# A graph block on one core: the symmetric cosines computed once, each unit's exponentials used for both directions

**Trace summary.** How to read it: one execution, slowest core, us unless ns; L and a number is a source line. 1 busy time by engine, 2 the same in 40 slices (tenths; PEclk the granted TensorE clock), 3 DMA queues, 4 the chain that set the end, 5 groups by cost and what they waited for, 6 DMA issues and landing times.

```text
span 1844.6 us, 44781 instructions
## 1 busy us (share of the span) xinstructions
PE 1826.4 (99%) x19602; PEld 1452.8 (79%) x19602; DVE 1240.1 (67%) x1495; ACT 1273.3 (69%) x1218; POOL 1223.8 (66%) x690
## 2 busy tenths in 40 slices
PE   7999999999999999999999999999999999999999
PEld 5777777777777777777777777777778888888888
DVE  8899998888997787778777877877775111011111
ACT  7989998888888889888988998898885000000000
POOL 7998999898988888888888888888871000000000
PEclk9999999999999999999999999999999999999999
DMA  9987877799978777677777777777438554545520
GB/s 148 162 141 103 102 111 120 95 113 121 108 107 101 107 103 102 95 92 104 93 101 100 106 103 100 110 96 113 112 109 292 200 176 176 180 166 197 192 103 12
DMA packets 196760, 229.38 MB, mean 124 GB/s; under 512 B 22484, under 2 KB 169940, under 8 KB 192468
## 3 DMA queue, kind: packets, MB, share of 16 engines
q0 software_dynamic: 141440, 67.12, 46.4%
q1 hardware_dynamic: 29700, 146.29, 21.7%
q10 hardware_dynamic: 25424, 13.11, 2.6%
HBM read 352.32 MB, written 75.50 MB: 232 GB/s over the span
## 4 chain that ended last, share of the span: by engine, by line
PE 96%; ACT 2%; DVE 1%; issue 1%; DMA 0%; ACTq 0%; DVEq 0%
PE cos_ps L1051 35%; PE cos_ps L1138 13%; PE top_ps L1097 12%; PE top_ps L1105 12%; PE top_ps L1099 12%; PE top_ps L1138 12%; ACT xe L570 1%; ACT ustage L566 1%; PE cos_ps L1112 0%; PE cos_ps L1027 0%; ACT asb L499 0%; DVE xe L913 0%; DVE ptmp L665 0%; DMA asb<-x_in 0%; ACT asb L480 0%
## 5 line engine op out<-in xcount | busy, mean ns | idle before, releaser
L423 POOL TENSOR_TENSOR ustage<-xe,ustage 128x1024 f16<-128x1024 f32 x512 | 1095.1, 2141 | 162.6 <-ACT xe L570 154.7
L913 DVE TENSOR_TENSOR xe<-cos_ps,arena 128x1024 f32<-128x1024 f32 x512 | 626.4, 1224 | 218.3 <-PE cos_ps L1051 132.9
L566 ACT ACTIVATE ustage<-xe,ebias,ab 128x1024 f16<-128x1024 f32 x512 | 635.1, 1240 | 125.0 <-DVE xe L913 123.9
L570 ACT ACTIVATE xe<-xe,ebias,ab 128x1024 f32<-128x1024 f32 x512 | 628.7, 1228 | 0.5 <-POOL ustage L423 0.4
L1097 PE MATMUL top_ps<-h,ustage 128*128 128x129 f16 x4096 | 516.0, 220 | 1.0 <-ACT asb L555 0.5
L1099 PE MATMUL top_ps<-hlo,ustage 128*128 128x128 f16 x4096 | 515.3, 219 | 0.0
L1099 PEld LDWEIGHTS top_ps<-hlo,ustage 128*128 128x128 f16 x4096 | 400.8, 98 | 58.6
L1097 PEld LDWEIGHTS top_ps<-h,ustage 128*128 128x128 f16 x4096 | 400.7, 98 | 56.5 <-ACT asb L555 3.7
L1105 PE MATMUL top_ps<-h,ustage 128*128 128x129 f16 x4096 | 315.8, 220 | 2.3 <-POOL ustage L423 2.3
L846 DVE TENSOR_REDUCE top_ps<-arena 128x8 f32<-128x1024 uint16 x256 | 311.6, 1217 | 0.0
L1051 PE MATMUL cos_ps<-uT_hi 128*128 128x512 f16 x1024 | 304.7, 379 | 2.7 <-DVE uT_lo L810 1.4
(11 more groups left out here) (139 smaller groups left out, 1058.1 us busy)
## 6 DMA issues: line engine op xcount, KB each, us to landing
at_scratch<-arena SPq DMA_DIRECT2D x128, 512.0 KB, 6.0
arena<-adj_in_dram POOLq DMA_DIRECT2D x120, 512.0 KB, 11.2
arena<-at_scratch SPq DMA_DIRECT2D x26, 2048.0 KB, 8.8
xe<-at_scratch SPq DMA_DIRECT2D x6, 2048.0 KB, 8.9
arena<-adj_in_dram POOLq DMA_DIRECT2D x16, 256.0 KB, 23.4
h_scratch<-asb SPq DMA_DIRECT2D x16, 256.0 KB, 7.6
arena<-h_scratch SPq DMA_DIRECT2D x16, 256.0 KB, 6.3
ustage<-h_scratch ACTq DMA_DIRECT2D x8, 512.0 KB, 4.1
```

The lines of the kernel that those rows point to most:

```text
L423: nc.gpsimd.tensor_tensor(elo[:, n % ES, :], ef[:, n % XS, :], ehi[:, n % ES, :], ALU.subtract).then_inc(elo_done, 1)
L566: nc.scalar.activation(ehi[:, n % ES, :], xm[:, n % XS, :], ACT.Exp, bias=ebias[:, 0:1], scale=ab[:, 1:2]).then_inc(ehi_done, 1)
L570: nc.scalar.activation(ef[:, n % XS, :], xm[:, n % XS, :], ACT.Exp, bias=ebias[:, 0:1], scale=ab[:, 1:2]).then_inc(ef_done, 1)
L913: nc.vector.tensor_tensor(xm[:, n % XS, :], cos_ps[:, slot_of(n), :], at8[:, m % W, :, n % B], ALU.mult).then_inc(x_done, 1)
```

**Old kernel.**

| | before |
|---|---|
| time, median of 3 runs | 1846.31 us (1846.31 to 1846.57) |
| span of the profiled execution | 1844.6 us |
| PE busy | 1826.4 us, 99% |
| PEld busy (weight loads) | 1452.8 us, 79% |
| DVE busy | 1240.1 us, 67% |
| ACT busy | 1273.3 us, 69% |
| POOL busy | 1223.8 us, 66% |
| PE share of the chain that ended last | 96% |

**Computes.**

```python
h = jnp.maximum(_layernorm(x, axis=-1), 0.0)
# with h in the place of x:
deg = jnp.clip(adj.sum(axis=1), 1.0)
dis = deg ** (-0.5)
adj_norm = dis[:, None] * adj * dis[None, :]
diffusion = adj_norm @ h - h
norms = jnp.maximum(jnp.linalg.norm(h, axis=-1), COS_EPS)
sim = h @ h.T / (norms[:, None] * norms[None, :])
attn = jax.nn.softmax(beta * sim * adj, axis=1)
return x + diffusion + jax.nn.sigmoid(alpha) * (attn @ h - h)
```

**Change tried.** A unit is still one tile of keys s against one panel of queries, but where the tile lies in a lower panel, the mirrored unit (queries s, keys of the panel) is no longer computed by itself. 288 units are left: 224 mirrored ones and 64 plain ones, in the blocks on the diagonal. The exponential is taken of the unmasked cosines, in PSUM; ScalarE then writes exp minus a constant c = exp(bias) in fp16 and VectorE its fp16 rest, interleaved as the halves of a 32-bit word. GpSimd multiplies the words by the adjacency (own direction, 24 matmuls). TensorE transposes the words of a mirrored unit as fp32, 8 transposes of 128 x 128, placed between the cosine products of the next unit; VectorE multiplies the transposed words by the adjacency of the other direction, 24 further matmuls sum them in one PSUM bank, and VectorE adds this to the sums in SBUF. c times the sum of all h is added to every row at the end. Mirrored units all hold their cosines in banks 0 and 1; banks 2 and 3 take the transposed words, or the cosines of every other plain unit. Part of the row sums are first halved on GpSimd. Rows now lie over the partitions in another order, and the scratch tensors and buffers are laid out anew.

```diff
...
+    UNITS = []
+    BLOCKS = []
+    for g in range(CH):
+        for f in range(g):
+            first, second = (2 * g + 1, 2 * g) if (g - f) % 2 else (2 * g, 2 * g + 1)
+            BLOCKS.append((len(UNITS), g, f, first, second))
+            UNITS += [(panel, s) for panel in (first, second) for s in range(16 * f, 16 * (f + 1))]
+        BLOCKS.append((len(UNITS), g, g, 2 * g, 2 * g + 1))
+        UNITS += [(2 * g, s) for s in range(16 * g, 16 * g + 8)]
+        UNITS += [(2 * g + 1, s) for s in range(16 * g, 16 * g + 16)]
+    END = len(UNITS)
+    def mirrored(n):
+        return 0 <= n < END and UNITS[n][1] // PT < UNITS[n][0]
...
+    SUMS_AT = {}
+    for n in range(END):
+        plain = not mirrored(n) and not mirrored(n - 1)
+        opens = mirrored(n) and not mirrored(n - 1) and n > 0
+        SUMS_AT.setdefault(n + (2 if plain or opens else 1), []).append(n)
+    SLOT = []
+    for n in range(END):
+        SLOT.append(0 if n == 0 or mirrored(n) or mirrored(n - 1) or SLOT[-1] else 1)
...
+        banks = ps("banks", [P, 8, HALF], fp32)
+        cos_at = [banks[:, 0:2, :], banks[:, 2:4, :]]
+        turned = banks[:, 2:4, :]
+        acc_ps = banks[:, 4:7, :]
+        back_ps = banks[:, 7, :]
...
-            def rest(n):
-                pool.wait_ge(ef_done, n + 1)
-                if n >= ES:
-                    pool.wait_ge(attn_done, n - ES + 1)
-                nc.gpsimd.tensor_tensor(elo[:, n % ES, :], ef[:, n % XS, :], ehi[:, n % ES, :], ALU.subtract).then_inc(elo_done, 1)
...
+            def own_mask(n, half):
+                of = slice(HALF * half, HALF * (half + 1))
+                pool.wait_ge(tail_done, 2 * n + half + 1)
+                if half == 0:
+                    pool.wait_ge(at_ready, F_TURNS[F_OF[n]] + 1)
+                    if n >= 3:
+                        pool.wait_ge(own_summed, n - 2)
+                nc.gpsimd.tensor_tensor(own_words[n % 3][:, of], words[n % 2][:, of], at8[F_OF[n] % 2][:, of, UNITS[n][1] % B],
+                                        ALU.mult).then_inc(own_masked, 1)
...
+            def halve_rows(k, part):
+                pool.wait_ge(rows_loaded[k % RS], 16 * Q * (k // RS + 1))
+                if halved[0]:
+                    pool.wait_ge(summed_h, halved[0])
+                halved[0] += 1
+                rows = rows_words[k % RS][:, 8 * part:8 * (part + 1), :]
+                link(nc.gpsimd.tensor_tensor(half_sums[:, :, :], rows[:, :, 0:32], rows[:, :, 32:64], ALU.add))
+                nc.gpsimd.tensor_tensor(half_sums[:, :, 0:16], half_sums[:, :, 0:16], half_sums[:, :, 16:32], ALU.add).then_inc(half_made, 1)
...
+            def exponential(n, of):
+                nc.scalar.activation(cos_at[SLOT[n]][:, of, :], cos_at[SLOT[n]][:, of, :], ACT.Exp, bias=ebias[:, 0:1],
+                                     scale=ab[:, 1:2]).then_inc(exp_done, 1)
+            def head(n, half):
+                if half == 0 and n >= 2:
+                    if mirrored(n - 2):
+                        act.wait_ge(turned_done, 2 * MIRROR[n - 1])
+                if n >= 2:
+                    act.wait_ge(own_masked, 2 * (n - 2) + half + 1)
+                nc.scalar.activation(halves16(words[n % 2])[:, HALF * half:HALF * (half + 1), 1], cos_at[SLOT[n]][:, half, :], ACT.Identity,
+                                     bias=cneg).then_inc(head_done, 1)
...
-                act.wait_ge(x_done, n + 1)
-                if n >= ES:
-                    act.wait_ge(attn_done, n - ES + 1)
-                nc.scalar.activation(ehi[:, n % ES, :], xm[:, n % XS, :], ACT.Exp, bias=ebias[:, 0:1],
-                                     scale=ab[:, 1:2]).then_inc(ehi_done, 1)
-                if n >= XS:
-                    act.wait_ge(elo_done, n - XS + 1)
-                nc.scalar.activation(ef[:, n % XS, :], xm[:, n % XS, :], ACT.Exp, bias=ebias[:, 0:1],
-                                     scale=ab[:, 1:2]).then_inc(ef_done, 1)
...
+                if mirrored(n):
+                    for half in range(2):
+                        act.wait_ge(cos_done, 2 * n + half + 1)
+                        exponential(n, slice(half, half + 1))
+                        exps[0] += 1
+                        act.wait_ge(exp_done, exps[0])
+                        head(n, half)
+                else:
+                    act.wait_ge(cos_done, 2 * n + 2)
+                    exponential(n, slice(0, 2))
+                    exps[0] += 1
+                    act.wait_ge(exp_done, exps[0])
+                    head(n, 0)
+                    head(n, 1)
...
-            def masked(n):
-                m = n // B
-                dve.wait_ge(at_ready, m + 1)
-                dve.wait_ge(cos_done, n + 1)
-                if n >= XS:
-                    dve.wait_ge(ef_done, n - XS + 1)
-                nc.vector.tensor_tensor(xm[:, n % XS, :], cos_ps[:, slot_of(n), :], at8[:, m % W, :, n % B], ALU.mult).then_inc(x_done, 1)
...
+            def tail(n, half):
+                dve.wait_ge(head_done, 2 * n + half + 1)
+                w = halves16(words[n % 2])[:, HALF * half:HALF * (half + 1), :]
+                nc.vector.scalar_tensor_tensor(out=w[:, :, 0], in0=cos_at[SLOT[n]][:, half, :], scalar=cneg, in1=w[:, :, 1],
+                                               op0=ALU.add, op1=ALU.subtract).then_inc(tail_done, 1)
+            def back_mask(n, half):
+                m = MIRROR[n]
+                j = PAIR_OF[n]
+                s = UNITS[n][1]
+                dve.wait_ge(turned_done, 2 * m + half + 1)
+                if (j, half) in M_READY:
+                    dve.wait_ge(at_ready, M_READY[(j, half)] + 1)
+                else:
+                    dve.wait_ge(at_back[j % 2], 16 * (2 * BACK_COUNT[j]))
+                if m >= 2 and half == 0:
+                    dve.wait_ge(back_summed, m - 1)
+                of = slice(HALF * half, HALF * (half + 1))
+                mask = at8[2 + 2 * (j % 2) + half][:, P * (s % PT):P * (s % PT + 1), :].rearrange("p i b -> p b i")
+                nc.vector.tensor_tensor(back_words[m % 2][:, of].rearrange("p (b i) -> p b i", b=B),
+                                        turned[:, half, :].rearrange("p (b i) -> p b i", b=B), mask, ALU.mult).then_inc(back_masked, 1)
+            def add_back(n):
+                m, s = MIRROR[n], UNITS[n][1]
+                dve.wait_ge(back_summed, m + 1)
+                dve.wait_ge(acc_copied, 3 * (COPY_OF[s // PT] + 1))
+                if adds[0]:
+                    dve.wait_ge(acc_added, adds[0])
+                dve.wait_ge(back_added, m)
+                return nc.vector.tensor_tensor(asb[:, s, 0:P + 1], back_ps[:, 0:P + 1], asb[:, s, 0:P + 1], ALU.add)
...
+            for n in range(END + 3):
+                for run in ADDED:
+                    last = RUN_END[run] - 1
+                    if last in SUMS_AT.get(n - 1, ()):
+                        add_acc(run)
+                        adds[0] += 3
+                if mirrored(n - 1):
+                    back_mask(n - 1, 0)
+                    back_mask(n - 1, 1)
...
+                if n < END:
+                    tail(n, 0)
+                if mirrored(n - 2):
+                    ins = add_back(n - 2)
...
+                    ins.then_inc(back_added, 1)
+                if n < END:
+                    tail(n, 1)
+                if n - 1 in SUMS_H:
+                    sum_halves(*SUMS_H[n - 1])
+                if n in TURN_AT:
+                    turn(TURN_AT[n])
+                if n in SUMS_V:
+                    sum_rows(*SUMS_V[n])
...
+            def turn_word(n, t):
+                return nc.tensor.transpose(turned[:, t // 4, P * (t % 4):P * (t % 4 + 1)], words[n % 2][:, P * t:P * (t + 1)], ident32[:, :])
...
+                behind = mirrored(n - 1)
+                to = cos_at[SLOT[n]]
+                for half in range(2):
+                    at = slice(PW * panel + HALF * half, PW * panel + HALF * (half + 1))
+                    last_in = [m for m in range(n) if SLOT[m] == SLOT[n]]
+                    if n == 1:
+                        pe.wait_ge(uT_copied, 2)
+                    if last_in:
+                        pe.wait_ge(tail_done, 2 * last_in[-1] + half + 1)
+                    if SLOT[n] == 1 and MIRROR[n]:
+                        pe.wait_ge(back_masked, 2 * MIRROR[n])
+                    pieces = []
+                    if behind:
+                        pe.wait_ge(tail_done, 2 * (n - 1) + half + 1)
+                        in_turned = [m for m in range(n) if SLOT[m] == 1]
+                        if in_turned:
+                            pe.wait_ge(tail_done, 2 * in_turned[-1] + half + 1)
+                        if MIRROR[n - 1]:
+                            pe.wait_ge(back_masked, 2 * (MIRROR[n - 1] - 1) + half + 1)
+                        nc.tensor.matmul(to[:, half, 0:256], uT_hi[:, own], uT_hi[:, at.start:at.start + 256], start=True, stop=False, skip_group_check=True)
```

(166 more changed lines are left out.)

1253 lines of the change are left out of this document (616 added, 637 removed), and 5 rows, old and new, of the table HSTATS.

**Estimate beforehand.** TensorE was taken as the bound: mirrored units 1089 us, plain units 192 us and turns 25 us make 1306 us against 1362 before, 56 us less, hence 1790 us, range 1755 to 1850.

**Effect.** Run time went up by 2.9%.

| | before | after |
|---|---|---|
| time, median (runs) | 1846.31 us (4) | 1900.12 us, 1899.08 to 1900.55 (4) |
| ratio to before | | 1.029, 95% interval 1.0276 to 1.0305 |
| span of the profiled execution | 1844.6 us | 1897.2 us |
| mean granted TensorE clock | 1.000 | 0.986 |

The changed kernel is slower by 54 us. The page after: busy us, share of the span, instructions; then the 40 slices; then groups of lines with busy us, mean ns and the idle time before them.

A forecast was written before the change was run, and what follows sets the result against it.

The forecast's parts named there:

- TensorE bounds the kernel before, and the mirrored unit costs it 4.86 us in place of two times 2.66: Units: TensorE sets the pace; one set of cosines saved, eight transposes added, 4.86 us against 5.31, 1089 us over 224 units.
- The price of 0.107 us for a transpose: Mirrored unit on TensorE: each fp32 transpose takes about 0.107 us, 0.86 us for the eight added.
- A plain unit takes 3.0 us: The 64 plain units: exponential, head and rest lose overlap and follow one another, 3.0 us each, 192 us.
- Turns and tighter waits cost 25 us: Turns between plain and mirrored stretches, and tighter waits, add 25 us in all.
- The other engines should just keep up: Mirrored unit: VectorE needs about 4 of 4.86 us, ScalarE has four half tiles, GpSimd a full tile at 2.1 us.
- exponential, head and rest of a half: Mirrored units with one cosine buffer: these take about 2.1 us plus hand-overs before the next cosines, within one period.
- The diffusion product stays: The diffusion product was expected to be unchanged; no time was saved or added for it.
- The way to the slow side: Mirrored unit stretched to 5.3 us by alternating products and transposes or VectorE's list: 100 us more, 1890 us; slower 0.16.

**Why the prediction was wrong.**

The prediction was 1790 us, 56 us faster, with a range of 1755 to 1850 us; measured were 1900 us, 54 us slower. The main cause is GpSimd. Its ordered list per unit (two half masks of 1.28 us, halving of row sums 1.3 us, often the issue of a load 0.95 us, and for six panels chains of small linked instructions) is longer than TensorE's unit in the plain stretches and beside the chains, and TensorE waits there for its masks. Without the halving the kernel took 1853 us, with the chains cut short 1850 us, with both and without the late addition of the sum of h to the attention sums 1818 us. With the halving kept but VectorE no longer waiting for its result it took 1896 us, and with the chains kept as long but their signals sent up to 2 us sooner 1897 us (ScalarE's waits for them fell from 60 to 40 us, against 31 us with the chains cut short). So the cost is mainly GpSimd's time itself. The halving did not slow VectorE either: its main instructions took 0.80 and 0.68 us with it and without.

Point by point:

- *TensorE bounds the kernel before, and the mirrored unit costs it 4.86 us in place of two times 2.66.* Right: 4.89 us in steady stretches, so about 95 us less for 224 of them (two times 2.66 is 5.32, not the 5.31 written). The price of 0.107 us for a transpose held between the products as well.
- *A plain unit takes 3.0 us.* It takes 2.8 us where nothing holds it, 13 us less over 64 units.
- *Turns and tighter waits cost 25 us.* This is the term that failed: above 4.89 and 2.8 us per unit the measured sum is 131 us, 1405 us in place of 1275. The units as a whole grew by 40 us (1365 to 1405 us) instead of shrinking by 56. The term was too small apart from GpSimd, too: with the halving, the long chains and the late addition taken out, the units still took 1330 us, 55 us above 1275, and the kernel 1818 us, 28 us above the forecast.
- *The other engines should just keep up.* This is the step behind it. The prediction listed for GpSimd "a full tile at 2.1 us" and left out the halving, the load issues and the chains, though the diff moves all but the loads onto it. Counted, they give 2.56 + 1.3 + 0.95 = 4.8 us against 4.89 us in a mirrored unit, which just fits, and against 2.8 us in a plain one, which does not. Averages hide it: GpSimd is busy for 66% of the span before and after, and for 88% of the stretch from 300 to 1300 us before and 86% after; what changed is how unevenly its work falls on the units. For the others the step held in steady stretches: VectorE was busy for 87% of the time from 1040 to 1060 us, and exponential, head and rest of a half took 2.4 us where 2.1 us were forecast, still within one period.
- *The diffusion product stays.* Nearly: from the end of ScalarE's work for the last unit to the end the kernel takes 464 us in place of 454. Leaving out the late addition gave 5 us of that; the rest was not isolated. The first unit starts 2.5 us later. 40 + 10 + 2.5 is the 52.6 us between the spans.
- *The way to the slow side: alternation of products and transposes, or VectorE's list, stretches the mirrored unit to 5.3 us, 1890 us.* The time came near by luck, the mechanism was another: the steady mirrored unit was not stretched, and the waits for GpSimd's halved sums, which did hold VectorE, gave back at most 4 us when taken away.

Part of the loss comes through the clock. Around holes in TensorE's work the granted clock fell for a time from 2.4 to 1.2 GHz: its mean was 0.83 of full speed in the ten microseconds from 830 us, where TensorE had been idle for 2.3 us, and 0.67 in those from 140 us, with idle times of 2.4 and 3.8 us. Over the whole execution the mean is 0.986 of full speed after the change and 0.996 with the halving, the long chains and the late addition taken out, so at most 27 us and 7 us of TensorE time were lost to it. Up to 20 of the 82 us between these two kernels may thus be the clock's, as a consequence of the holes; these runs do not separate the two.

What stays open: the 55 us above the steady unit times in the kernel with all three taken out, 23 of them in the first two blocks and the rest at block ends and at the turns between plain and mirrored units. In all kernels the first two plain units behind a mirrored stretch take at least 4.1 and 4.0 us in place of 2.8; the single cosine buffer may be why, and no run tested it. And no run moved the halving to another engine in a kernel that still computes everything, so what a repaired version would take was not tried.

**What to carry to other kernels.**

When a change takes work from the busiest engine, write out the ordered list of every other engine per unit, with issues of DMAs and the small linked instructions in it, and hold it against the new period of each kind of unit: here GpSimd's list fitted the long unit (4.8 of 4.89 us) and, where loads and halving fell on it, not the short one (4.6 against 2.8 us). An engine at 66% of the span can be the bound in the stretches that matter. To tell a full engine from a late signal, keep the instructions and drop the dependence on them: if the time stays, the engine is full. Check in the trace that the waits are really gone.

**What the runs showed of the hardware.**

- While GpSimd ran eight back-to-back instructions of 2.45 us with two SBUF inputs, VectorE's cast of 128x512 from SBUF to SBUF took 2.42 us in place of 0.42 us, and its subtraction with both inputs in SBUF 2.57 in place of 0.69 us: each waited about one GpSimd instruction. The Trainium skill, SBUF — State Buffer, in "Who interferes with whom", has VectorE's two-input SBUF instructions and its fast copies and casts shut out fully by a GpSimd instruction that holds the shared ports. The trace agrees. Row sums of 128x1024 took VectorE 1.21 us between 300 and 1300 us, where GpSimd was busy for 86% of the time.
- A mask of 128x512 in fp32 takes GpSimd 1.28 us. A subtraction of that size from SBUF, fp32 less fp16, takes GpSimd 1.12 us and VectorE 0.69 us, a ratio of 1.6. The Trainium skill, GPSIMD Engine Reference, in "Engine selection", calls two-input elementwise work about twice as slow there; the trace has it somewhat closer.
- A GpSimd instruction of 8 columns costs 0.2 us, 0.28 us with its link to the next. Cutting 26 linked instructions for each of six panels, three wide ones of 0.8 us among them, was worth 50 us.
- fp32 transposes between fp16 products cost 0.107 us each and the granted clock stayed at 1.00 from 880 to 1430 us, with eight of them in each mirrored unit.
